# Scaling the queries of both heads of a pair in one operation in a decayed linear attention

### What does this kernel compute?

```python
q = (x @ W_q).reshape(Bn, Tn, H, dk)
k = (x @ W_k).reshape(Bn, Tn, H, dk)
v = (x @ W_v).reshape(Bn, Tn, H, dv)
a = jax.nn.sigmoid(x @ W_gate + b_gate).reshape(Bn, Tn, H, dk)

def step(S, qkva):
    q_t, k_t, v_t, a_t = qkva
    S = a_t[..., None] * S + k_t[..., None] * v_t[..., None, :]
    o_t = jnp.einsum('bhk,bhkv->bhv', q_t, S)
    return (S, o_t)
...
out = jnp.moveaxis(outs, 0, 1).reshape(Bn, Tn, H * dv)
return out @ W_o
```

### What was edited?

The loop over the two heads, each on its 64 partitions and its block, becomes one operation over all 128 partitions and both blocks, with the decays broadcast over the blocks. It also multiplies the quarters of `qp` that hold zeros. The wait and the semaphore stay.

```diff
-                            for a in range(2):
-                                rows = slice(64 * a, 64 * a + 64)
-                                ins = dve.tensor_tensor(qp[rows, s, a, :], qp[rows, s, a, :], edge[0][rows, j, :], ALU.mult)
-                            ins.then_inc(sem("levelled"), 1)
+                            dve.tensor_tensor(qp[:, s], qp[:, s], edge[0][:, j, :].unsqueeze(1).broadcast_to([P, 2, S]), ALU.mult).then_inc(sem("levelled"), 1)
...
-                            for a in range(2):
-                                rows = slice(64 * a, 64 * a + 64)
-                                q = halves(qp[rows, s, a, :], h)[:, :, 1, :]
-                                ins = dve.tensor_tensor(q, q, two[rows, :, 0:1].broadcast_to([64, S // (2 * h), h]), ALU.mult)
-                            ins.then_inc(sem("levelled"), 1)
+                            q = qp[:, s].rearrange("p a (n two h) -> p a n two h", two=2, h=h)[:, :, :, 1, :]
+                            decay = two[:, :, 0:1].unsqueeze(1).broadcast_to([P, 2, S // (2 * h), h])
+                            dve.tensor_tensor(q, q, decay, ALU.mult).then_inc(sem("levelled"), 1)
```

### Where does the old version spend its time?

How to read it: one execution, slowest core, us unless ns; L and a number is a source line. 1 busy time by engine, 2 the same in 40 slices (tenths; PEclk the granted TensorE clock), 3 DMA queues, 4 the chain that set the end, 5 groups by cost and what they waited for, 6 DMA issues and landing times. The chain is left out here.

```text
span 2141.8 us, 35837 instructions
## 1 busy us (share of the span) xinstructions
PE 1834.6 (86%) x12150; PEld 1443.8 (67%) x12150; DVE 1518.2 (71%) x3918; ACT 810.3 (38%) x2405; POOL 696.0 (32%) x919
## 2 busy tenths in 40 slices
PE   5857989898989898888678799889989898989897
PEld 3645767676767676767455477677767686867776
DVE  4555868686867686868565578786868777777787
ACT  1223545455554555555222233333332323332322
POOL 0013545454545454545132222221212221212122
PEclk9667999999998999999798799999999999999999
DMA  5000000000000000000300000000000000000000
GB/s 141 0 0 1 1 0 0 0 0 0 0 0 0 0 0 0 0 0 0 146 0 0 1 1 1 0 0 0 0 0 0 0 0 0 0 0 0 0 0 20
DMA packets 13500, 16.69 MB, mean 8 GB/s; under 512 B 5256, under 2 KB 11408, under 8 KB 13088
## 3 DMA queue, kind: packets, MB, share of 16 engines
q1 hardware_dynamic: 12512, 16.01, 2.3%
q10 hardware_dynamic: 960, 0.33, 0.1%
HBM read 15.29 MB, written 1.05 MB: 8 GB/s over the span
## 5 line engine op out<-in xcount | busy, mean ns | idle before, releaser
L1108 POOL TENSOR_TENSOR kk<-kk,edge 128x128 f32<-128x128 f32 x448 | 199.1, 444 | 693.4 <-PE bank L1214 690.3
L1214 PE MATMUL bank<-qp,kk 128*128 128x128 f32 x1792 | 291.6, 288 | 58.9 <-DVE qp L1059 58.8
L1214 PEld LDWEIGHTS bank<-qp,kk 128*128 128x128 f32 x1792 | 239.3, 190 | 123.4 <-DVE qp L1059 107.2
L1741 ACT ACTIVATE sc<-bank,nmax 128x256 f32<-128x256 f32 (+1 forms) x512 | 210.1, 420 | 289.0 <-DVE nmax L1621 289.0
L1053 DVE COPY_PREDICATED pT<-level,bank 128x256 f32<-128x256 uint32 x448 | 233.2, 520 | 94.6 <-PE bank L1214 87.9
L1059 DVE TENSOR_TENSOR qp<-qp,edge 64x128 f32<-64x128 f32 x896 | 274.4, 306 | 6.1
L1539 POOL TENSOR_TENSOR sc<-sc,rr 128x512 f32<-128x512 f32 (+1 forms) x224 | 220.2, 985 | 163.7 <-DVE rr L1532 157.3
L1141 ACT ACTIVATE hm<-bank,b 128x256 f32<-128x256 f32 x256 | 121.3, 474 | 378.6 <-PE bank L1182 377.5
L1621 DVE TENSOR_REDUCE nmax<-bank 128x2 f32<-128x512 f32 (+1 forms) x192 | 132.7, 691 | 45.5 <-PE bank L1824 39.5
L1182 PE MATMUL bank<-xnT,w 128*128 128x256 f32 x512 | 153.1, 381 | 0.0
L1406 POOL TENSOR_TENSOR k3T<-k3T,tk 64x512 f32<-64x512 f32 x66 | 83.2, 1261 | 186.6 <-DVE tk L1386 186.6
(11 more groups left out here) (340 smaller groups left out, 3742.2 us busy)
## 6 DMA issues: line engine op xcount, KB each, us to landing
w<-in_W SPq DMA_DIRECT2D x2, 2048.0 KB
wqkvg<-in_W_qkvg SPq DMA_DIRECT2D x1, 2048.0 KB
out_x<-x SPq DMA_DIRECT2D x1, 1024.0 KB, 5.1
level<-in_c_level SPq DMA_DIRECT2D x1, 896.0 KB
selk<-in_w_selk SPq DMA_DIRECT2D x1, 768.0 KB, 5.0
wink<-in_w_wink SPq DMA_DIRECT2D x1, 768.0 KB, 6.7
wdq<-in_w_dq SPq DMA_DIRECT2D x1, 576.0 KB, 5.5
up<-in_up2T SPq DMA_DIRECT2D x1, 512.0 KB, 3.7
```

What stands on the lines that cost most here:

```text
L1108: pool.tensor_tensor(k, k, two[:, :, 1:2].broadcast_to([P, S // (2 * h), h]), ALU.mult).then_inc(sem("keyed"), 1)
L1214: mm = pe.matmul(ps[:, t * P:(t + 1) * P], kk[:, s, t * P:(t + 1) * P], q, start=True, stop=True)
L1741: ins = act.activation(sc[:, i % RS, h * kn:(h + 1) * kn], ps[:, h * kn:(h + 1) * kn], ACT.Exp, bias=nmax[:, i % RS, h:h + 1], accum_out=r ...
```

### What were the times without the change?

| what | value |
|---|---|
| median of 3 runs (lowest, highest) | 2138.45 us (2133.74, 2159.12) |
| the profiled execution, its span | 2143.58 us, 2141.8 us |
| granted TensorE clock, mean share | 0.936 |
| busy over the span: TensorE, its weight loads | 1834.6 us (86%), 1443.8 us (67%) |
| busy over the span: VectorE, ScalarE, GpSimd | 1518.2 us (71%), 810.3 us (38%), 696.0 us (32%) |
| line 1059, VectorE, 896 operations of 64x128 | 274.4 us, mean 306 ns |
| line 1053, VectorE, 448 operations of 128x256 | 233.2 us, mean 520 ns |
| line 1108, GpSimd, 448 operations of 128x128 | 199.1 us, mean 444 ns |

### Faster or slower?

The edit saved 2.7% of the run time.

| | before | after |
|---|---|---|
| median (lowest, highest) | 2144.58 us (2133.74, 2159.12), 4 runs | 2086.19 us (2080.89, 2090.48), 4 runs |
| ratio, 95% interval | | 0.9725 (0.9687 to 0.9762) |
| span of the profiled execution | 2141.8 us | 2082.2 us |
| granted TensorE clock, mean share | 0.936 | 0.938 |
| one sequence of layer 3, from its first matmul to that of the next | 112.91 us | 106.12 us |

The kernel became 58 us faster, 2.7%. The last line of the table holds for the sequence from which the rows of before come; over the first seven sequences the mean period went from 113.36 to 106.37 us, which is 7.0 us, and eight times that is 56 us. All of the gain but a few microseconds lies in the loop that was changed.

The account below looks back on a forecast made before the run. VectorE was not the bound on average (TensorE busy 101.26 of 113 us per sequence) but close in short steps. Waits give 2 to 4 us, the rest about 1: 4 per sequence, 32 in all, so 2106 us, 8 in 10 within 2082 to 2130.

Parts of the forecast that it names:

- That the kernel would be faster, by less than VectorE saves: Layer 3: about 10 us of VectorE saved per sequence, most of it off the path, 4 us reaching the end.
- the likeliest case: Whole kernel: a time within 2% of before, chance 0.64; faster by over 2% had 0.32, slower 0.04.
- The price of the two scalings: Query scaling per level step: 0.58 us for two operations becomes about 0.42 us for one, 0.16 us less, 56 times per sequence.
- Those alone nearly fill the 0.94 us: Short steps: four score matmuls and two expert matmuls nearly fill 0.94 us on TensorE, so the gain is confined to waits.
- The gain confined to the waits: TensorE's 13 waits per sequence, 7.3 us together: each shrinks by 0.16 to 0.32 us, giving 2 to 4 us.
- The ceiling of 58 us: All of TensorE's waits for the query scaling together, 58 us, taken as the most the change could gain.
- What is on the path and what is not: Layer 3: most of VectorE's saving is off the path; waits, first steps and short weight-load waits bring 4 us per sequence.
- Occupied engine or latency of a pair: Follow-up theories for short steps: VectorE's time per step sets the pace, or one pair's chain from scores to next scores.
- The way to the other side: Wide scaling at small blocks runs nearer 0.7 than 0.42 us, VectorE sets the 0.94 us steps: about 2185 us; slower 0.04.

Follow-up runs that it names:

- the high half narrow: Kernel before, still two scalings per step: first block over all 128 partitions, second over partitions 64 to 127; 2150.61 us, ratio 1.0029.
- the low half narrow: Kernel before, still two scalings per step: first block over partitions 0 to 63, second over all 128; 2105.17 us, ratio 0.9817.

### Why the prediction held in its range and missed in its sum

The main cause of the measured outcome, 58 us less (ratio 0.9725), is VectorE's time in the short steps of the level recurrence: from the start of the query scaling to the next operation it took 0.61 us before and 0.34 us after. About two thirds of the gain had nothing to do with the number of operations. In the kernel before, the scaling of the second head ran on partitions 64 to 127, between operations that start at partition 0, and was the only one that overlapped with neither neighbour. With that start undone (the first block over partitions 0 to 63 as before, the second over all 128, still two operations) the kernel took 0.9817 of the time of before; with its mirror image (the first block over all, the second over 64 to 127) it took 1.0029. Merging the two operations into one brought the rest: on one chip, two operations over all partitions took 0.9827 (0.9785 to 0.9868), and one wide operation in all steps but the first of each pair 0.9756 (0.9738 to 0.9774).

- **That the kernel would be faster, by less than VectorE saves: right.** The prediction said that about 10 us of VectorE per sequence would be saved and 4 would reach the end, 32 us in all, and gave 2106 us with 2082 to 2130 as the range. It was 14.7 and 7 us, and 2086 us: inside the range by 4 us, thanks to its width, but nearly twice the gain in the sum, and on the other side of the 2% line than the likeliest case.
- **The price of the two scalings: the step that failed.** The prediction subtracted durations, 0.58 us for the two and 0.42 us for the wide one, which gave 0.16 us. The 0.42 us came out (0.429 us in the mean), though the row given for it had 0.452 us and no working led from one to the other. But VectorE's operations overlap: after the change the next operation starts 0.34 us after the wide scaling, while before it started 0.61 us after the first of the two. The saving is 0.27 us per step. The sum should have gone from start to start; the timeline of before already had the 0.61 us. The prediction's own figures gave a sign: a copy of 0.43 us and scalings of 0.58 us "without a gap" make 1.01 us, and the step had 0.94.
- **"Those alone nearly fill the 0.94 us": held, but not for every short step.** The prediction held that TensorE's four score matmuls and two expert matmuls nearly fill a short step, so that nothing is gained there. Two such steps in a row, matched by the order of the matmuls, took 0.98 and 0.95 us before and 1.02 and 0.98 us after. But four of the short steps that end with a marked wait have only the score matmuls: three of them fell from 0.93, 0.84 and 0.93 us to about 0.45 us each, the fourth from 0.96 to 0.79 us.
- **The gain confined to the waits: right in place, too small in size.** The prediction let each of TensorE's 13 waits for the scaling in a sequence shrink by one or two savings of 0.16 us, and added about 1 us for the rest. The starts of these 13 steps hold 5.75 us of the gain, 0.44 us each in the mean, and the rest is 0.9 us. With 0.27 us for the saving, one or two of them at each of the 13 starts make 3.5 to 7.0 us, which has the 5.75 us in it. So it was the price that failed and not the path.
- **The ceiling of 58 us: not one.** TensorE's idle time fell from 11.74 to 7.45 us per sequence, 4.3 us. But its busy time fell too, from 101.17 to 98.67 us, 2.5 us, with the same matmuls at the same clock share of 0.98; 2.0 of them lie in the score matmuls (36.5 to 34.5 us). A group of four of these shows 0.72 us when it had waited for VectorE and 0.61 us when its weights came early. Part of a wait thus stands in the trace as busy time. That the gain equals the 58 us of marked waits is chance: 23.3 us of them are still there.
- **What is on the path and what is not: right in kind.** Most of the steps in which TensorE has more experts, projections or values beside the scores did not change (4.45 us before and after for two such steps, with VectorE busy 1.98 and then 1.60 us); 35 of the 55 intervals between the starts of the scores moved by less than 0.05 us. That is why half of the 14.7 us was lost. The first step of each pair added little: with the wide operation everywhere but there the ratio was 0.9756, whose interval overlaps that of the full change.
- **Occupied engine or latency of a pair: both.** A useless 64x128 operation behind each wide scaling, 0.21 us of VectorE, raised the ratio to 0.9909 when TensorE was released behind it, and to 0.9863 when TensorE was released ahead of it. So about three quarters of that loss is VectorE's time and a quarter the later release.
- **The way to the other side**, a wide operation slowed to 0.7 us by its small blocks and broadcast decays, did not come: it takes 0.405 us at best and 0.598 at worst, 0.429 in the mean, and about 0.03 us more at small blocks.

Two scalings with the same number of operations, columns and lanes took 0.40 us from the first to the next operation when both began at partition 0, and 0.62 us when one began at partition 64. The Trainium skill's page "VectorE: DVE Perf Modes", in the section "Two Vector instructions with no wait between them", says that a vector instruction starts only when every earlier one has finished if an input or its output begins in another quadrant of 32 partitions than the last one there; the traces agree. The prediction did not use it; with it, the two holds per step, of the second scaling and of the operation behind it, could have been read from the diff.

### What carries over to other kernels?

Price an operation on VectorE from its start to the start of the next one, since neighbours overlapped here, mostly by 0.07 to 0.10 us, unless one of them began at partition 64 and the other at 0. The loop over the two halves of the partitions paid for that twice per turn, so try to let operations begin at the same partition, even if they multiply zeros on the way. Before calling an engine's busy time fixed, see in which stretches the other engine is full: a saving counts mostly there, and part of a wait can hide in matmuls that look longer. When two traces run the same matmuls in the same order, compare them start by start, and not by steps that look alike. To learn whether a merge helps by fewer operations or by their shape, run the old number of operations in the new shape.

### What was not expected of the hardware?

Two scalings of 128 columns took VectorE 0.62 us from the first to the next operation when one of them began at partition 64, and 0.40 us when both began at partition 0, whether the other was 64 or 128 partitions wide. Twice the lanes cost nothing: an operation of 128 columns took about 0.28 us on either width.

GpSimd's key scalings, which did not change, were longer in every run in which VectorE's scalings overlapped with their neighbours on both sides: 444 ns in the mean before and 445 with the high half narrow, but 463 with two operations over all partitions, 470 with the wide operation in all steps but the first of each pair, 477 after the change, 502 with the low half narrow, and 502 and 532 with the useless operation ahead of and behind the signal. No trace marks a wait of the score matmuls for them, and why they grow was not tried.
